# Mix stages: row buffers, order inside a slot, and the instructions that pick groups and experts

**Trace summary.** One profiled execution on the slowest core, in us unless ns is written; L12 is line 12 of the kernel. 1 busy time (PEld: TensorE's weight loads), 2 busy tenths in 40 slices (PEclk: granted clock), 3 DMA queues, 4 the chain that ended last, 5 costly groups with the idle time before them and its releaser, 6 DMA issues. The chain is left out here.

```text
span 2817.0 us, 49907 instructions
## 1 busy us (share of the span) xinstructions
PE 2400.0 (85%) x15468; PEld 1782.0 (63%) x15468; DVE 1662.7 (59%) x3647; ACT 1340.5 (48%) x3215; POOL 1284.9 (46%) x1358
## 2 busy tenths in 40 slices
PE   4799999676399999669999999999978984999993
PEld 2343333454299999646666666666656764999993
DVE  3678887688355555346656665666537773555551
ACT  1367776111155555435665665656611112565551
POOL 0100000256557888723333333333404553878885
PEclk8789999788699999879999999999989996999996
DMA  3123332133468777721111111111134534787775
GB/s 92 58 91 122 108 119 88 65 128 114 148 144 184 162 178 164 142 82 48 52 55 46 51 51 56 49 47 51 58 110 143 164 125 149 163 180 163 169 172 101
DMA packets 214969, 309.17 MB, mean 110 GB/s; under 512 B 19644, under 2 KB 170111, under 8 KB 214680
## 3 DMA queue, kind: packets, MB, share of 16 engines
q1 hardware_dynamic: 144872, 177.44, 20.2%
q0 software_dynamic: 69808, 127.64, 19.6%
q10 hardware_dynamic: 128, 2.10, 0.2%
HBM read 133.84 MB, written 157.19 MB: 103 GB/s over the span
## 5 line engine op out<-in xcount | busy, mean ns | idle before, releaser
L1507 POOL TENSOR_SCALAR hb_pr<-hb_pr,hb_rec 128x128 f32<-128x128 f32 (+3 forms) x512 | 262.4, 529 | 426.2 <-DVE hb_rec L1699 426.2
L1650 ACT ACTIVATE hb_pr<-hb_p_s,hb_nmax 128x128 f32<-128x128 f32 (+3 forms) x512 | 265.0, 524 | 221.5 <-DVE hb_nmax L1695 221.5
L1355 POOL DMA_INDIRECT token_rows<-ea_y,ea_token x160 | 260.7, 1629 | 90.1 <-issue 50.8
L1355 POOL DMA_INDIRECT token_rows<-eb_y,eb_token x160 | 261.4, 1633 | 87.7 <-issue 48.1
L1695 DVE TENSOR_REDUCE hb_nmax<-hb_p_s 128x2 f32<-128x256 f32 (+3 forms) x256 | 204.4, 820 | 12.0 <-issue 5.2
L1586 PE MATMUL hb_p_t<-k_ident,hb_pr 128*128 128x128 f32 x1280 | 179.2, 279 | 29.0 <-POOL hb_pr L1507 20.5
L758 DVE TENSOR_REDUCE ha_nmax<-ha_p_s 128x1 f32<-128x512 f32 x256 | 174.9, 690 | 47.3 <-PE ha_p_s L620 40.7
L696 ACT ACTIVATE ha_pt<-ha_p_t 128x512 f32<-128x512 f32 x256 | 146.4, 598 | 85.7 <-PE ha_p_t L636 83.7
L1586 PEld LDWEIGHTS hb_p_t<-k_ident,hb_pr 128*128 128x128 f32 x1280 | 141.1, 141 | 70.5 <-issue 31.2
L565 POOL DMA_DIRECT2D expert_in<-ha_blank x32 | 28.1, 877 | 332.8 <-ACT ha_pt L696 322.3
L945 POOL DMA_INDIRECT expert_in<-mb_h,mb_index x128 | 126.9, 992 | 78.5 <-DVE mb_index L866 40.0
(11 more groups left out here) (391 smaller groups left out, 6736.5 us busy)
## 6 DMA issues: line engine op xcount, KB each, us to landing
ea_w<-in_L_ffn_w SPq DMA_DIRECT2D x96, 256.0 KB
eb_w<-in_L_ffn_w SPq DMA_DIRECT2D x96, 256.0 KB
expert_in<-ha_blank POOLq DMA_DIRECT2D x32, 722.5 KB, 4.5
ea_xin<-expert_in SPq DMA_DIRECT2D x32, 722.5 KB
expert_in<-hb_blank POOLq DMA_DIRECT2D x32, 722.5 KB, 4.5
eb_xin<-expert_in SPq DMA_DIRECT2D x32, 722.5 KB
heads_b_out<-hb_o SPq DMA_DIRECT2D x64, 256.0 KB, 2.0
mb_oT<-heads_b_out SPq DMA_DIRECT2D x8, 2048.0 KB, 13.2
```

The source lines that it names most:

```text
L1355: eng.indirect_dma_start(T["xs"], bass.IndirectOffsetOnAxis(ap=token[x.p][:, i:i + 1], axis=0), y[x.p % 2][:, i, :], None, bounds_check=TO ...
L1507: ins = eng.tensor_scalar(pr[x.p % 2][:, h, part], pr[x.p % 2][:, h, part], rec[:, t, h:h + 1], 1.0, ALU.mult, ALU.mult)
L1650: ins = eng.activation(pr[x.p % 2][:, h, part], p_s[t % 2][:, h, 0:(t + 1) * P], ACT.Exp, bias=nmax[:, t, h:h + 1], accum_out=sums[:, t, h ...
```

**Old kernel.**

| what | value |
|---|---|
| kernel, median of 3 | 2820.56 us |
| the profiled execution, its time / its span | 2818.6 us / 2817.0 us |
| TensorE, VectorE, ScalarE, GpSimd busy | 85%, 59%, 48%, 46% |
| window 495 to 755 us, which holds mix a | 260 us: TensorE 160.4, VectorE 181.3, ScalarE 41.2, GpSimd 135.0 us busy, granted clock 0.82 |
| window 2040 to 2355 us, which holds mix b | 315 us: TensorE 244.3, VectorE 186.1, ScalarE 43.7, GpSimd 137.7 us busy, granted clock 0.88 |

**Reference program.**

```python
x = x + attn_a(_layernorm(x))
x = x + ffn(_layernorm(x))      # mix a, then experts
x = x + attn_b(_layernorm(x))
x = x + ffn(_layernorm(x))      # mix b, then experts

# in ffn: E = 32 experts, K = 4 picked, G = 8 groups of 4, LG = 4 groups kept
scores = jax.nn.softmax(xf @ wg.T, axis=-1)
sg = scores.reshape(-1, G, E // G)
group_scores = sg.max(axis=-1)
_, gtop = jax.lax.top_k(group_scores, LG)
...
masked = jnp.where(keep_g[:, :, None], sg, -jnp.inf).reshape(-1, E)
_, idx = jax.lax.top_k(masked, K)
w = jnp.take_along_axis(scores, idx, axis=1)
w = w / (w.sum(-1, keepdims=True) + 1e-09) * ROUTE_SCALE
...
fe = idx.reshape(-1)
oh = jax.nn.one_hot(fe, E, dtype=jnp.int32)
pos = (jnp.cumsum(oh, axis=0) * oh).sum(-1) - 1
keep = pos < cap
dest = jnp.where(keep, fe * cap + pos, E * cap)
...
z = jax.nn.silu(xf @ sw1) * (xf @ sw3) @ sw2    # the shared expert
return (y + z).reshape(shape)
```

**Modification.**

- Four row buffers (`h2`, `picked`, `index`) in place of two, two of `h2t`; the transposed attention output keeps two.
- The pipeline is one slot deeper: batch n is projected and gets its moments in slot n, is normalised, transposed, gated and routed in slot n+1, and is counted, placed, scattered and sent through the shared expert in slot n+2. VectorE begins a slot with `place`. `up` is split in two halves with `counts` between them. The result of the shared expert's last product goes to the banks of `p_x`.
- GpSimd issues a batch's 16 row writes in two halves, with the normalisation's power of the newer batch between them.
- Groups and experts are picked by `max` (the eight largest of each row of a tile) and `match_replace` (marks the places of given values), one instruction per tile of 128 tokens, in place of comparisons with one-hot masks; `place` gets the row numbers of a token's four picks by `max` as well. The order in which a token's four picks stand no longer matters: a row goes to each of its places with all weights in it.
- Constants that nothing uses any more are left out of the setup.

A "..." stands for lines left out, also for long removed blocks, which stand in the kernel above.

```diff
-def route(eng, C, M, u, b, chain):
...
-    chain.step(eng.tensor_reduce(M.group[:], M.score[:].rearrange("p t (g j) -> p t g j", j=EG), AX, ALU.max))
...
-    chain.step(eng.tensor_reduce(M.top[:], M.best[:].rearrange("p k t -> p t k"), AX, ALU.add))
+    chain.step(eng.tensor_tensor(score, score, bc(M.rec[:], E), ALU.mult))
+    chain.did(eng.tensor_reduce(M.group[:, :, 0:G], score.rearrange("p t (g j) -> p t g j", j=EG), AX, ALU.max))
+    chain.join_apart(C)
+    for t in range(QT):
+        chain.did(eng.max(M.best[:, t, :], M.group[:, t, 0:G]))
+    chain.join()
+    chain.did(eng.tensor_copy(M.group_top[:, :, 0:KEEP_G], M.best[:, :, 0:KEEP_G]))
+    chain.join_apart(C)
+    for t in range(QT):
+        chain.did(eng.match_replace(M.group_rest[:, t, :], M.group_top[:, t, :], M.group[:, t, :], -4.0))
+    chain.join()
+    chain.step(eng.tensor_scalar(M.kept[:], M.group_rest[:, :, 0:G], -2.0, None, ALU.is_lt))
+    chain.did(eng.tensor_scalar(M.dropped[:], M.kept[:], -1.0, None, ALU.add))
+    by_group = score.rearrange("p t (g j) -> p t g j", j=EG)
+    chain.step(eng.tensor_tensor(by_group, by_group, M.kept[:].unsqueeze(3).to_broadcast([P, QT, G, EG]), ALU.mult))
+    chain.did(eng.tensor_tensor(by_group, by_group, M.dropped[:].unsqueeze(3).to_broadcast([P, QT, G, EG]), ALU.add))
+    chain.join_apart(C)
+    for t in range(QT):
+        chain.did(eng.max(M.best[:, t, :], M.score[:, t, 0:E]))
+    chain.join()
+    chain.did(eng.tensor_copy(M.score_top[:, :, 0:TOPK], M.best[:, :, 0:TOPK]))
+    chain.join_apart(C)
+    for t in range(QT):
+        chain.did(eng.match_replace(M.rest[:, t, :], M.score_top[:, t, :], M.score[:, t, :], -4.0))
+    chain.join()
+    eng.tensor_scalar(M.picked[u][:], M.rest[:, :, 0:E], -2.0, None, ALU.is_lt).then_inc(M.picked_ready, 1)
+    chain.step(eng.tensor_reduce(M.top[:], M.best[:, :, 0:TOPK], AX, ALU.add))
     chain.step(eng.tensor_scalar(M.top[:], M.top[:], 1e-9, None, ALU.add))
     chain.step(eng.reciprocal(M.rec[:], M.top[:]))
     eng.wait_ge(M.picked_ready, b + 1)
-    chain.step(eng.tensor_tensor(M.weight[:], M.weight[:], M.picked[u][:], ALU.mult))
-    chain.did(eng.tensor_tensor(M.h2[u][:, :, D:D + E], M.weight[:], bc(M.rec[:], E), ALU.mult))
+    chain.step(eng.tensor_tensor(score, score, M.picked[u][:], ALU.mult))
+    chain.did(eng.tensor_tensor(M.h2[u][:, :, D:D + E], score, bc(M.rec[:], E), ALU.mult))
     chain.did(eng.tensor_copy(M.h2[u][:, :, ROW - 1].bitcast(U32), C.token[:, b, :]))
-def place(eng, C, M, u, b, chain):
+    chain.join()
+def place(eng, C, M, u, b, chain, scattered_before):
...
-    chain.step(eng.tensor_tensor(M.place[:], M.place[:], rows(C.slot0[:], QT), ALU.add))
...
-    eng.tensor_scalar(M.index[u][:], M.dest[:], float(SLOTS), None, ALU.min).then_inc(M.index_ready, 1)
+    chain.step(eng.tensor_tensor(M.place[:], rows(C.slot0[:], QT), M.place[:], ALU.subtract))
+    chain.step(eng.tensor_tensor(M.place[:], M.place[:], M.over[:], ALU.subtract))
+    chain.did(eng.tensor_tensor(M.place[:], M.place[:], M.picked[u][:], ALU.mult))
+    chain.join_apart(C)
+    for t in range(QT):
+        chain.did(eng.max(M.dest[:, t, :], M.place[:, t, :]))
+    chain.join()
+    chain.did(eng.tensor_scalar(M.dest[:, :, 0:TOPK], M.dest[:, :, 0:TOPK], BEYOND - SLOTS, -1.0, ALU.max, ALU.mult))
+    wait_apart(eng, C, M.scattered[u], scattered_before)
+    chain.join()
+    eng.tensor_scalar(M.index[u][:], M.dest[:, :, 0:TOPK], BEYOND, None, ALU.add).then_inc(M.index_ready, 1)
...
-    R = 2
+    R = 4
...
+            def scatter(x, tiles):
+                for t in tiles:
+                    for k in range(TOPK):
+                        eng.indirect_dma_start(
+                            T["xe"], bass.IndirectOffsetOnAxis(ap=M.index[x.p][:, t, k:k + 1], axis=0),
+                            h2[x.p][:, t, :], None, bounds_check=SLOTS - 1, oob_is_err=False).then_inc(M.scattered[x.p], 16)
             def slot(u, item):
-                if x := item(0):
-                    norm.gpsimd(eng, C, x.n)
-                if x := item(1):
+                if x := item(2):
                     wait_apart(eng, C, M.index_ready, x.n + 1)
-                    for k in range(TOPK):
...
-            pipeline(eng, B, R, 1, slot)
+                    scatter(x, range(0, HT))
+                if y := item(0):
+                    norm.gpsimd(eng, C, y.n)
+                if x:
+                    scatter(x, range(HT, QT))
+            pipeline(eng, B, R, 3, slot)
             for u in range(R):
...
+            def gated(x, m):
+                eng.wait_ge(act_ready, x.n * DK + (m + 1))
+                eng.tensor_tensor(hid[:, m, :], act[:, m, :], p_3[m][:], ALU.mult).then_inc(hid_ready, 1)
             def slot(u, item):
+                if z := item(2):
+                    chain = Chain(eng, placing, z.n * PLACE_STEPS)
+                    place(eng, C, M, z.p, z.n, chain, z.turn * (PICKS * 16))
+                    assert chain.n == PLACE_STEPS, chain.n
                 if x := item(1):
-                    chain = Chain(eng, routing, x.n * MIX_CHAIN)
-                    route(eng, C, M, x.p, x.n, chain)
+                    norm.applied(eng, C, lambda t: C.x[:, x.n, t, :], x.n, lambda t: h2[x.p][:, t, 0:D],
+                                 lambda: wait_apart(eng, C, M.scattered[x.p], x.turn * (PICKS * 16)), normed)
+                if z:
+                    gated(z, 0)
+                    gated(z, 1)
+                if y := item(0):
+                    residual(y, [p[:].rearrange("p t d -> p (t d)") for p in p_y], y_psum[y.p % 2], uses(y) + 1, x_done)
+                    wait_apart(eng, C, x_done, (y.n + 1) * 2)
+                    norm.moments(eng, C, lambda t: C.x[:, y.n, t, :], y.n)
+                if x:
+                    chain = Chain(eng, routing, x.n * ROUTE_STEPS)
+                    probabilities(eng, C, M, x.n, chain)
+                if x:
+                    chosen(eng, C, M, x.p, x.n, chain)
+                    assert chain.n == ROUTE_STEPS, chain.n
+                if z:
+                    residual(z, [p[:] for p in p_x], z_psum, z.n + 1, z_done)
+            pipeline(eng, B, R, 3, slot)
+        @block.scalar
+        def _(eng):
+            def slot(u, item):
+                if z := item(2):
                     for m in range(DK):
-                        eng.wait_ge(act_ready, x.n * DK + (m + 1))
...
-                    eng.activation(act[:, m, :], p_1[m][:], ACT.Silu).then_inc(act_ready, 1)
+                        eng.wait_ge(up_psum, z.n * DK + (m + 1))
+                        wait(eng, hid_ready, z.n * DK - DK + (m + 1))
+                        eng.activation(act[:, m, :], p_1[m][:], ACT.Silu).then_inc(act_ready, 1)
+                if x := item(1):
+                    eng.wait_ge(h2t_psum, x.n + 1)
+                    wait(eng, up_psum, x.n * DK - DK)
+                    for k in range(DK):
+                        eng.activation(h2t[x.p % 2][:, k, :], p_x[k][:], ACT.Copy).then_inc(h2t_ready, 1)
+                    eng.wait_ge(M.logit_ready, x.n + 1)
+                    eng.activation(M.score[:, :, 0:E], M.score[:, :, 0:E], ACT.Exp).then_inc(M.exp_ready, 1)
+            pipeline(eng, B, R, 3, slot)
...
-            def up(x):
...
-                    ins.then_inc(up_psum, 1)
+            def up(x, m):
+                if m == 0:
+                    wait(eng, hid_ready, x.n * DK - 1)
+                else:
+                    wait(eng, z_done, x.n * 2)
+                for p, w in ((p_1[m], C.sw1), (p_3[m], C.sw3)):
+                    for k in range(DK):
+                        ins = eng.matmul(p[:], w[:, k, m * P:(m + 1) * P], h2t[x.p % 2][:, k, :], start=(k == 0), stop=(k == DK - 1))
+                ins.then_inc(up_psum, 1)
             def counts(x):
...
-            ahead = 2 if attention == "a" else 1
             def slot(u, item):
+                if z := item(2):
+                    up(z, 0)
+                    counts(z)
+                    up(z, 1)
+                if y := item(0):
+                    projected(y, range(0, HT))
                 if x := item(1):
                     turned(x)
-                if y := item(0):
-                    projected(y, range(0, ahead))
+                if y:
+                    projected(y, range(HT, QT))
                 if x:
                     gate(x)
-                    up(x)
...
-            pipeline(eng, B, R, 1, slot)
+                if z:
+                    down(z)
+            pipeline(eng, B, R, 3, slot)
```

More of the change, by code:

```diff
@@ L54 @@
 PICKS = TOPK * QT
+TOP = 8
 HT = QT // 2
-MIX_CHAIN = 52
+ROUTE_STEPS, PLACE_STEPS = 33, 11
+BEYOND = float(1 << 21)
 def wait(eng, sem, value):
@@ L118, in join, with join_apart @@
         self.eng.wait_ge(self.sem, self.base + self.n)
+    def join_apart(self, C):
+        wait_apart(self.eng, C, self.sem, self.base + self.n)
     def step(self, ins):
@@ L206, in _ @@
```

(142 more changed lines are left out.)

33 lines of the change are left out of this document (5 added, 28 removed).

**Outcome.** New time over old: 0.9904, so faster.

The changed kernel took 2793.68 us (median of 4 runs, 2784.43 to 2798.21) against 2819.31 us for the kernel before on the same chip (median of 4): a ratio of 0.9904, 95% interval 0.9875 to 0.9933. It is faster, by 25.6 us, about half of the 53 us that were forecast, and 1.7 us above the stated range.

The account below looks back on a forecast made before the run. VectorE's picking chain was taken to bound mix a, with GpSimd's row writes next, and TensorE mix b. Savings of 36 us in mix a and about 17 us in mix b gave 2820.6 - 53 = 2767 us, range 2738 to 2792.

Parts of the forecast that it names:

- the 53 us that were forecast: Whole kernel: 36 us saved in mix a and 17 us in mix b, from 2820.6 to 2767 us.
- the stated range: Whole kernel: a time between 2738 and 2792 us, 8 times in 10.
- the serial picking chain on VectorE: Mix a: 13.2 of the 27.1 us between successive batches' logits, from logits to picks, bounds the stage.
- GpSimd's 21.7 us of row writes a batch: Mix a's next limit: 16 writes of 0.973 us with 0.32 us of issue each, plus about 1 us for the power.
- the 22.5 taken: Mix a: 22.5 us a batch for eight batches, so the last write starts near 714 us against 750.4.
- One sum in it: VectorE's work a batch: about 11 us taken away, 3 to 6 us given back, leaving 16 to 19 us.
- TensorE's 28.4 us of work a batch: Mix b: TensorE, busy 56.7 of 62 us, comes first, and its 28.4 us a batch hardly shrink.
- the steady slots: Mix b: a gain of about 1.5 us in each steady slot, part of about 17 us saved.
- the 6 us that were forecast for the end of the stage: End of mix b: some 6 us gained, as the last two slots have no projection.
- Before the first rows of mix b: Start of mix b, before the row writes: no gain, as the whole projection now comes ahead of the gate.
- The way to slower that was named as the strongest: Both mix stages: eight-maxima and marking instructions cost about 1.5 us, not 0.3; time near 3040 us; slower had chance 0.03.

**Why the prediction was wrong.**

Mix a and mix b are the two stages that the change touches, each with eight batches that run in overlapping slots (a slot is the time from one batch to the next); `up` is the pair of products that begins the shared expert's work, the counts are TensorE's small products of the picks, and stage times are from one execution each.

**Mix a: right but for the size.** The prediction said that the serial picking chain on VectorE sets mix a, that the change halves it, and that GpSimd's 21.7 us of row writes a batch is the next limit, for 36 us less. The chain fell from 13.2 to 6.5 us and the stage by 33.6 us. The slot is 23.9 us rather than the 22.5 taken, since TensorE's clock is low in the second half of `up` here too (6.70 us in place of 3.60); with the waits filled by useless matmuls batches followed at 21.9 us, and GpSimd waited only 1.2 us between 560 and 680 us, so it was the limit, as forecast. One sum in it is off: 22.4 us of VectorE's work a batch, less 11, plus 3 to 6, is 14.4 to 17.4 us and not 16 to 19; 15.8 us were measured.

**Mix b: this step failed.** The prediction said that TensorE's 28.4 us of work a batch hardly shrink and that the steady slots gain about 1.5 us each, 17 us for the stage with its end. The slots grew from 30.7 us on average to 33.95 us, and the stage lengthened by 10.4 us. This difference of 27 us is as large as the whole miss (2793.7 against 2767). TensorE's busy time was taken as a floor that the new order would come near to; the loop that the new order makes was not followed. In it, VectorE starts when the newest batch's projection ends: it adds that to the residual, takes the moments, turns the logits of the batch before into picks, and only then adds the shared-expert result of the batch before that. The counts wait for the picks, and the second half of `up`, whose products go to the banks that hold this result, waits for the addition. VectorE's round takes 12.7 us (2166.59 to 2179.32 us in the trace), in which TensorE has 9.1 us of work (the gate's logits, the shared expert's last product, the first half of `up`, the counts). The other 3.6 us are the two waits. Nor did the 6 us that were forecast for the end of the stage appear: from the end of the last projection to the experts' first load it took 66.4 us in place of 59.7.

**The main cause of what was measured.** The kernel is faster because mix a gained 33.6 us, and by 25.6 us rather than 53 because mix b lost 10.4 in place of gaining 17. The cause of that loss is these waits with the lower clock they bring: 3.6 us of standing still, and then 6.50 us rather than 3.60 for the half behind them. In the kernel before a slot had one wait of 2.6 us, with a lower clock behind it in some slots only. Three runs show it. With the residual's addition moved ahead of the picking and the counts behind both halves of `up`, mix b's slot fell to 27.5 us and the stage from 311.6 to 280.5 us, and the kernel took 2767.0 us. With useless matmuls in the waits the half took 3.70 us at a granted clock of 1.00, the slot 31.16 us, and the kernel 2768.3 us; in the first slot of the same execution that had no such matmuls, the half took 6.16 us. With only the residual's addition moved, the wait went over to the picks, the slot stayed at 33.6 us, and the kernel took 2798.8 us. The cause of mix a's gain is joint: with the new instructions alone mix a gained 9.8 us and the kernel took 2804.2 us, as VectorE then waited up to 6.3 us a slot for one of two row buffers; with the whole change, its four buffers and deeper pipeline with it, mix a gained 33.6 us. The shares of the buffers and of the deeper pipeline were not measured apart.

**The clock.** The prediction had no term for it, although its rows showed a granted clock below 1.00 in the kernel before. The Trainium skill, "TensorE: Matmul & The Clock Gate", section "HAM oscillation — how this bites in real kernels", tells of a wait that comes back in each round of a loop, lets the clock gate close and makes every round start at half rate. The trace agrees: behind the pair of waits the granted clock was 0.55, mostly at the lower level of 1.2 GHz in place of 2.4, and the half took 6.3 to 6.7 us in every steady slot of mix b.

**Before the first rows of mix b** no gain was forecast, and 9.6 us were gained; without this luck the miss would be larger. The first logits do come 6 us later in the stage, behind the whole projection as forecast, but the first row numbers stand 10.4 us behind them (2070.7 to 2081.1 us) in place of 26.2 (2095.5 to 2121.7): the picking is shorter, and placing no longer stands behind the next batch's residual and moments in VectorE's order.

**The way to slower that was named as the strongest** was that the new instructions cost about 1.5 us each. They do not: four of them take 0.37 or 0.47 us.

**Left open.** A second home for the shared expert's result, so that the second half of `up` need not wait for its addition, was not tried. From the start of the last row write to the experts' first load it is 8.0 to 8.7 us in the changed kernel and 5.6 to 5.7 before, and 5.5 to 5.7 with the new instructions alone. What fills these 2 to 3 us was not tried.

**What to carry to other kernels.**

The busy time of the engine that bounds a stage is a floor only while it is fed: when an order in a slot is changed, follow one round of the loop across the engines, and compare the time the other engine needs with the work that this one has meanwhile. When two dependencies end at the same late chain, moving one of them only hands the wait to the other; move the consumer as well. A short wait that comes back in every round can cost nearly as much again in TensorE's clock as it is long (here 2.9 us behind 3.6), so read the granted clock of the stretch behind it, and note that an order that is best for one stage (mix b, 27.5 us a slot) can be worse for another that shares the code (mix a took 9.2 us more with that order).

**What the runs showed of the hardware.**

- The clock fell in every steady slot of mix b of the changed kernel: what came before was 1.51 us idle, some 0.4 us of small bf16 matmuls, and 2.08 us idle. In the kernel before, one wait of 2.6 us a slot was followed by a granted clock of 1.00 in some slots and of 0.74 over 5.9 us in others, with the same instructions around it; what decides between the two no run shows.
- Adding 3.4 us of matmuls a slot, in which TensorE had stood still, made the kernel 25 us faster (2793.7 to 2768.3 us).
- A marking instruction is two in the trace, a load of the values (0.08 to 0.09 us) and the replacement (0.15 to 0.18 us). The Trainium skill, "VectorE: DVE Perf Modes", section "Two Vector instructions with no wait between them", lists it as two instructions too. In the trace they overlap, so that four pairs on 36 elements a partition took from 619.00 to 619.74 us.
